# The graph stage's split incidence: low part in bf16 against fp16 rows, transposes two groups ahead woven between the products, mask by ScalarE's sign

## The diff under test

1. The low part of the incidence is stored as bf16 and multiplied with an fp16 copy of the rows (`cur_16`, made by GpSimd at the start) in place of fp32r with fp32r.
2. The transposes of group g+2 stand between the products of group g, one block ahead of each pair of products; what they wait for is waited for at the start of the products. VectorE's `incidence` calls move one group earlier, and `split_hi` and `split_lo` of group g+1 are issued where those of group g were.
3. ScalarE makes the mask (8-bit) and its count in one instruction from the adjacency, Sign(2^60 a - 2^-90), with -1 saturating to 0 in the mask; the sum of signs plus N is twice the count. GpSimd's and VectorE's `mask_of` go.

```diff
@@ -21,7 +22,8 @@
 W_TOP = 2.0 ** 14
 H_TOP = 2.0 ** 15
 X_SCALE = 256.0
-LEAST = 2.0 ** -126
+MASK_SCALE = 2.0 ** 60
+MASK_BIAS = -(2.0 ** -90)
 
 
 def is_static(v):
...
@@ -113,9 +115,10 @@
         with ExitStack() as st1:
             cur_f = sb("cur_f", [P, 2, XCH, D], F32, st1)
         w_parts = sb("w_parts", [P, 2, W], F16, st2)
-        mask = sb("mask", [P, 2, N], BF16, st2)
+        mask = sb("mask", [P, 2, N], U8, st2)
         inc_hi = sb("inc_hi", [P, 2, GW], F32R, st2)
-        inc_lo = sb("inc_lo", [P, 2, GW], F32R, st2)
+        inc_lo = sb("inc_lo", [P, 2, GW], BF16, st2)
+        cur_16 = sb("cur_16", [P, JC, D], F16, st2)
         stats = sb("stats", [P, 2, XCH, 6], F32, st2)
         mom = sb("mom", [P, 2, XCH, 2], F32, st2)
         sdev = sb("sdev", [P, 2, XCH], F32, st2)
...
@@ -777,6 +774,7 @@
 
             for c in range(NT // XCH):
                 pool.wait_ge(cur_hi_ready, c + 1)
+                nc.gpsimd.tensor_copy(cur_16[:, c * XCH:(c + 1) * XCH, :], cur_f[:, c % 2, :, :]).then_inc(cur_16_ready, 1)
                 nc.gpsimd.tensor_tensor(cur[:, c * XCH:(c + 1) * XCH, 1, :], cur_f[:, c % 2, :, :],
                                         cur32[:, c * XCH:(c + 1) * XCH, 0, :], ALU.subtract).then_inc(cur_ready, 1)
 
...
@@ -788,13 +786,6 @@
                     nc.gpsimd.tensor_tensor(w_parts[:, 1, cols], w_in[:, which, cols], w_parts[:, 0, cols], ALU.subtract
                                             ).then_inc(w_parted, 1)
 
-            def mask_of(t, u, g):
-                wait_apart(pool, inc_ready, (t - 2) * GROUPS + g + 1)
-                if g == 0:
-                    wait_apart(pool, adj_loaded[u % 4], (t // 4 + 1) * 16 if is_static(t) else (t - u % 4) * 4 + 16)
-                nc.gpsimd.tensor_scalar(mask[:, u % 2, g * GW:(g + 1) * GW], adj_t[:, u % 4, g * GW:(g + 1) * GW],
-                                        LEAST, 0.0, ALU.min, ALU.max).then_inc(mask_ready_pool, 1)
-
             def epilogue(t, u):
 
                 pool.wait_ge(part_ready, t + 1)
...
@@ -854,14 +841,18 @@
                                      ).then_inc(cur_hi_ready, 1)
 
             def count(t, u, g):
-                wait_mask(act, t, g)
-                m = mask[:, u % 2, g * GW:(g + 1) * GW]
-                nc.scalar.activation(m, m, ACT.Copy, scale=1.0 / LEAST, accum_out=cnt4[:, u % 2, g:g + 1]).then_inc(count_ready, 1)
+                if g == 0:
+                    act.wait_ge(adj_loaded[u % 4], (t // 4 + 1) * 16 if is_static(t) else (t - u % 4) * 4 + 16)
+                if not is_static(t) or t >= 2:
+                    act.wait_ge(inc_ready, (t - 2) * GROUPS + g + 1)
+                cols = slice(g * GW, (g + 1) * GW)
+                nc.scalar.activation(mask[:, u % 2, cols], adj_t[:, u % 4, cols], ACT.Sign, bias=mask_bias[:, 0:1], scale=MASK_SCALE,
+                                     accum_out=cnt4[:, u % 2, g:g + 1]).then_inc(count_ready, 1)
 
             def sqrt_count(t, u):
 
                 act.wait_ge(cnt_ready, t + 1)
-                nc.scalar.activation(root[:, u % 2:u % 2 + 1], cnt[:, u % 2:u % 2 + 1], ACT.Sqrt, bias=eps_head[:, 0:1]
+                nc.scalar.activation(root[:, u % 2:u % 2 + 1], cnt[:, u % 2:u % 2 + 1], ACT.Sqrt, bias=eps_head[:, 0:1], scale=0.5
                                      ).then_inc(root_ready, 1)
 
             def split_hi(t, u, g):
...
@@ -957,34 +948,36 @@
             ln_apply(2)
             ln_root(3)
             ln_apply(3)
+            split_hi(0, 0, 0)
 
             def step(t, u, i):
                 start = is_static(t) and t == 0
                 behind = lambda k: not is_static(t) or t >= k
                 ahead = lambda k: not is_static(t) or t + k < NT
                 for g in range(GROUPS):
-                    split_hi(t, u, g)
+                    if g + 1 < GROUPS:
+                        split_hi(t, u, g + 1)
+                    elif ahead(1):
+                        split_hi(t + 1, u + 1, 0)
                     if start and g <= 1:
                         for c in (2 * g + 4, 2 * g + 5):
                             ln_root(c)
                         for c in (2 * g + 4, 2 * g + 5):
                             ln_apply(c)
-                    if start and g == 2:
+                    if start and g == 0:
                         for q in range(GROUPS):
                             count(1, 1, q)
+                    if g == 0 and ahead(1):
+                        sqrt_count(t + 1, u + 1)
                     if g == 0 and behind(1):
                         add_half(t - 1, u - 1)
-                        if ahead(1):
-                            count(t + 1, u + 1, GROUPS - 1)
-                    if g >= 1 and ahead(2) and not start:
-                        count(t + 2, u, g - 1)
-                    if start and g == 3:
-                        for q in range(GROUPS - 1):
-                            count(2, 2, q)
+                    if ahead(2) and not start:
+                        count(t + 2, u + 2, g)
+                    if start and g >= 2:
+                        for q in range(2):
+                            count(2, 2, 2 * g - 4 + q)
                     if g == 1 and behind(2):
                         high(t - 2, u - 2)
-                    if g == 2 and ahead(1):
-                        sqrt_count(t + 1, u + 1)
                     if g == 2 and behind(1):
                         root_variance(t - 1, u - 1)
                         store(t - 1, u - 1)
...
@@ -1040,12 +1036,6 @@
                 for k in range(half, XCH):
                     nc.vector.tensor_scalar(cur_f[:, c % 2, k, :], x_in[:, c % 4, k, :], mom[:, c % 2, k, 0:1],
                                             rstd[:, c % 2, k:k + 1], ALU.subtract, ALU.mult).then_inc(cur_f_ready_dve, 1)
-
-            def mask_of(t, u, g):
-                if g == 0:
-                    dve.wait_ge(adj_loaded[u % 4], (t // 4 + 1) * 16 if is_static(t) else (t - u % 4) * 4 + 16)
-                nc.vector.tensor_scalar(mask[:, u % 2, g * GW:(g + 1) * GW], adj_t[:, u % 4, g * GW:(g + 1) * GW],
-                                        LEAST, 0.0, ALU.min, ALU.max).then_inc(mask_ready, 1)
 
             def head_scale(t, u):
                 b = u % 2
...
@@ -1155,53 +1143,69 @@
             incidence(0, 0, 0)
             ln_norm(3)
             incidence(0, 0, 1)
+            ln_stats(4)
+            incidence(0, 0, 2)
+            split_lo(0, 0, 0)
 
             def step(t, u, i):
                 start = is_static(t) and t == 0
                 behind = lambda k: not is_static(t) or t >= k
                 ahead = lambda k: not is_static(t) or t + k < NT
+
+                def next_lo(g):
+                    if g + 1 < GROUPS:
+                        split_lo(t, u, g + 1)
+                    elif ahead(1):
+                        split_lo(t + 1, u + 1, 0)
+
                 for g in range(GROUPS):
-                    if start and g <= 1:
-                        for c in (2 * g + 4, 2 * g + 5):
-                            ln_stats(c)
-                    split_lo(t, u, g)
-                    if start and g <= 1:
-                        incidence(t, u, g + 2)
-                        for c in (2 * g + 4, 2 * g + 5):
-                            ln_norm(c)
-                    if start and g == 1:
-                        for q in range(GROUPS):
-                            mask_of(1, 1, q)
                     if start:
+                        if g == 0:
+                            ln_stats(5)
+                            next_lo(g)
+                            incidence(0, 0, 3)
+                            ln_norm(4)
+                            ln_norm(5)
+                            head_scale(1, 1)
+                        if g == 1:
+                            ln_stats(6)
+                            ln_stats(7)
+                            next_lo(g)
+                            head_scale2(1, 1)
+                            ln_norm(6)
+                            ln_norm(7)
+                            incidence(1, 1, 0)
                         if g == 2:
-                            degree(t, u)
-                            head_scale(1, 1)
+                            next_lo(g)
+                            degree(0, 0)
+                            incidence(1, 1, 1)
                         if g == 3:
-                            head_scale2(1, 1)
-                            degree2(t, u)
-                            incidence(1, 1, 0)
-                            incidence(1, 1, 1)
+                            next_lo(g)
+                            degree2(0, 0)
+                            incidence(1, 1, 2)
                         continue
+                    if g == 0 and ahead(1):
+                        head_scale(t + 1, u + 1)
+                    next_lo(g)
                     if g == 0:
                         if u == 3 or (u == 1 and (not is_static(i) or i >= 1)):
```

(70 more changed lines are left out.)

## What the kernel has to compute

```python
def _L0_gnn_ref(cur, incidence_m):
    mask = incidence_m > 0
    head = mask.astype(incidence_m.dtype)
    head = head / jnp.maximum(jnp.sqrt(jnp.sum(head * head, axis=-1, keepdims=True)), EPS)
    inc = incidence_m + head
    edge_fea = inc @ cur
    edge_degree = jnp.sum(inc, axis=-1, keepdims=True)
    return edge_fea / edge_degree
...
x = x + _L0_gnn_ref(_layernorm(x, axis=-1), adj)      # adj: 4096 x 4096, nonnegative, sparse
x = x + moe_ffn(_layernorm(x, axis=-1))               # 8 experts, top 2
```

## Where the time went without the edit

| what | value |
|---|---|
| time, median of 3 (lowest to highest) | 1009.74 us (1007.8 to 1011.22) |
| the profiled execution: time, span | 1009.86 us, 1008.0 us |
| busy: PE, DVE, ACT, POOL | 914.4, 670.1, 613.7, 532.2 us |
| the chain of waits: PE, DVE, ACT | 86%, 7%, 2% of the span |
| 150 to 450 us: PE busy, DVE busy, ACT busy, POOL busy | 300.0, 262.1, 223.9, 180.4 us of 300 |
| granted TensorE clock, 0 to 30, 30 to 60, 150 to 450 us | 1.00, 0.80, 1.00 |

### Profiler output for the unedited kernel

The page is one execution under the profiler, slowest core; times in us unless marked ns, Lnnn a source line. Parts: engine busy times, 40 slices in busy tenths (PEclk is TensorE's granted clock), DMA queues, the critical chain, the costliest instruction groups (busy, mean ns, idle before and its releaser), DMA issues.

```text
span 1008.0 us, 23376 instructions
## 1 busy us (share of the span) xinstructions
PE 914.4 (91%) x7205; PEld 820.3 (81%) x7206; DVE 670.1 (66%) x1214; ACT 613.7 (61%) x1057; POOL 532.2 (53%) x461
## 2 busy tenths in 40 slices
PE   0689999999999999999996259999999999999994
PEld 0579999899999999999996148888898898898883
DVE  6967888888988888888888934344344444444431
ACT  5677777776777767777655125554554565565450
POOL 3444576555665656756545023555555555465553
PEclk9889999999999999999998559999999999999997
DMA  6745756557665566565435737333233233233322
GB/s 218 289 174 195 280 203 255 186 211 270 222 241 203 197 261 252 221 220 189 165 111 200 269 140 264 74 49 53 42 53 53 42 49 52 48 47 53 49 37 31
DMA packets 56522, 155.44 MB, mean 154 GB/s; under 512 B 9696, under 2 KB 43808, under 8 KB 48160
## 3 DMA queue, kind: packets, MB, share of 16 engines
q1 hardware_dynamic: 32944, 127.28, 34.1%
q0 software_dynamic: 13824, 19.18, 12.1%
q10 hardware_dynamic: 9712, 8.44, 2.5%
HBM read 119.88 MB, written 35.00 MB: 154 GB/s over the span
## 4 chain that ended last, share of the span: by engine, by line
PE 86%; DVE 7%; issue 2%; ACT 2%; DMA 2%; POOL 0%; SPq 0%; POOLq 0%; DVEq 0%; ACTq 0%
PE acc_ps L1264 22%; PE h_ps L505 19%; PE y_ps L520 18%; PE acc_ps L1269 12%; PE tr_ps L1249 11%; PE xt_ps L490 2%; PE lg_ps L1293 1%; DMA adj_tiles<-in_adj_dram 1%; DVE lane_hot L413 1%; DVE adj_tiles L1064 1%; PE ep_ps L1284 1%; ACT mask L859 1%; DVE half_val L410 1%; DVE half_hot L406 1%; PE ep_ps L1300 1%
## 5 line engine op out<-in xcount | busy, mean ns | idle before, releaser
L1264 PE MATMUL acc_ps<-cur,inc_hi 128*128 128x512 f32 x1024 | 371.5, 400 | 2.6 <-DVE inc_lo L1079 2.6
L1269 PE MATMUL acc_ps<-cur,inc_lo 128*128 128x256 f32 x1024 | 292.0, 290 | 5.3 <-DVE inc_lo L1079 5.3
L551 ACT ACTIVATE h_f<-h_ps,b_scaled,relu_scale 128x256 f32<-128x256 f32 x288 | 142.3, 558 | 184.5 <-PE h_ps L505 184.5
L1264 PEld LDWEIGHTS acc_ps<-cur,inc_hi 128*128 128x128 f32 x1024 | 194.5, 190 | 40.9 <-DVE inc_lo L1079 3.0
L1064 DVE SCALAR_TENSOR_TENSOR adj_tiles<-mask,rinv,adj_tiles 128x1024 f32<-128x1024 bf16 x128 | 204.5, 1598 | 0.0
L1269 PEld LDWEIGHTS acc_ps<-cur,inc_lo 128*128 128x128 f32 x1024 | 195.6, 191 | 7.1 <-DVE inc_lo L1079 5.8
L1079 DVE TENSOR_TENSOR inc_lo<-tr_ps,inc_hi 128x1024 fp32r<-128x1024 f32 x128 | 156.0, 1219 | 65.5 <-ACT inc_hi L870 65.3
L505 PE MATMUL h_ps<-x_t,w_resident 128*128 128x256 f16 x1728 | 196.7, 274 | 1.9 <-DVE x_t L589 1.0
L520 PE MATMUL y_ps<-w_resident,h_hl 128*128 x1728 | 194.4, 273 | 0.0
L603 DVE TENSOR_TENSOR h_hl<-h_f,h_hl 128x1024 f16<-128x1024 f32 x72 | 88.2, 1225 | 156.8 <-ACT h_hl L558 156.8
L505 PEld LDWEIGHTS h_ps<-x_t,w_resident 128*128 x1728 | 170.0, 98 | 23.0 <-issue 2.3
(11 more groups left out here) (137 smaller groups left out, 693.4 us busy)
## 6 DMA issues: line engine op xcount, KB each, us to landing
adj_tiles<-in_adj_dram SPq DMA_DIRECT2D x32, 2048.0 KB, 7.7
w_in<-in_L_ffn_w_dram SPq DMA_DIRECT2D x16, 1024.0 KB, 8.0
split_weights<-w_parts SPq DMA_DIRECT2D x16, 1024.0 KB, 5.9
w_resident<-split_weights SPq DMA_DIRECT2D x8, 2048.0 KB, 9.0
x_in<-in_x_dram SPq DMA_DIRECT2D x8, 512.0 KB, 5.3
x_res<-in_x_dram SPq DMA_DIRECT2D x32, 128.0 KB, 7.5
out_dram<-x ACTq DMA_DIRECT2D x32, 128.0 KB, 1.7
expert_inputs<-xhl ACTq DMA_DIRECT2D x32, 128.0 KB, 1.8
```

Source lines behind the costliest of these rows:

```text
L551: nc.scalar.activation(h_f[:, f, :], h_ps[:, f, :], ACT.Relu, bias=b1s[:, bass.ds(e, 1), f], scale=ch[:, bass.ds(e, 1)]).then_inc(relu_rea ...
L1264: return nc.tensor.matmul(acc, inc_hi[:, g % 2, j * P:(j + 1) * P], cur[:, jc, :, :].rearrange("p h d -> p (h d)"), start=(jc == 0), stop= ...
L1269: return nc.tensor.matmul(acc[:, 0:D], inc_lo[:, g % 2, j * P:(j + 1) * P], cur[:, jc, 0, :], start=False, stop=False)
```

## Measured

Run time went up by 2.4%.

The change makes the kernel slower: 1034.65 us (1033.52 to 1035.87, 4 runs) against 1010.02 us before in the same comparison, a ratio of 1.0245 with a 95% interval of 1.0226 to 1.0264. The profiled execution has a span of 1032.4 us, 24.4 us more than before.

The account below looks back on a forecast made before the run. TensorE was taken to bound the graph stage: 34 us gained from 15.6 to 14.5 us a tile, mostly lost to a new wait (15.2 to 15.6), plus 6 us from masks and 3 at the start: 1000 us, range 972 to 1026.

Parts of the forecast that it names:

- the price of a woven transpose: Graph stage, TensorE: a woven transpose costs 0.06 us instead of 0.13, a triple 0.41, a group 3.3 instead of 3.8.
- TensorE alone at 14.5 us a tile: Graph stage: without waits, TensorE needs 14.5 us a tile instead of 15.6, giving back about 34 us; doubted as reachable.
- the wait at 0.9 us on top: Start of the products: waiting for VectorE's low part and incidence brings a tile from 14.5 to 15.2 to 15.6 us.
- The chain: Between groups of products: high part 1.01, low part 1.22, incidence 1.28 to 1.64, with handoffs and restart near 4.1 us.
- what the forecast added as a supplement: VectorE in the graph stage: `residual` and `scale_weights` stand between the parts and add about 0.8 us a tile.
- a saving of 0.2 us a tile: Graph stage: GpSimd's masks go, incidence stays nearer 1.28 us; 0.2 us for each of 31 tiles, 6 us.
- The start: Kernel start: VectorE drops its masks there, which saves 3 us.
- The forecast's path to 1025 us: Graph stage: ScalarE takes up the high part late, adding 0.4 us per group pair, 0.8 us a tile: 1025 us.

## Afterwards

### Why the prediction was wrong

**The main cause.** The change makes TensorE wait, before each group of products, for an incidence that VectorE begins only after the low part of the next group. Where VectorE has one more operation between the two, the incidence comes too late: at 37 of 74 groups, 14.7 us in 300, which is 0.79 us a tile. That wait is the whole loss in the tiles. With the wait moved into the middle of the products (and the transposes into their second half, a weaving that costs TensorE no less: 3.68 us a group against 3.64), the 31 tiles went from 500.7 to 477.5 us (480.2 before the change) and the kernel from 1034.65 to 1014.22 us. With VectorE's order turned round and TensorE left as changed, it took 1021.91 us. What is left of the loss beside the tiles is the start and the time after the tiles: the first tile's products end 2.2 us later, and what follows the last takes 1.7 us more.

**The step that failed is the price of a woven transpose.** The forecast gave it 0.06 us, on the ground that its weight load would be hidden under the high product, and took 0.13 us for one in a block. The load was hidden: it ran from 302.74 to 302.88 under a product that had begun at 302.63, and was over 0.06 us before the transpose began. But the transpose cost about what it costs in a block. With the low part in fp32r the woven triple took 0.460 us and the pair alone 0.347, so 0.11 us; with the low part in bf16 it took 0.455 and the pair 0.36, so 0.10 us. And the 0.13 was an eighth of the 1.04 us of a merged row of eight, which holds the whole 0.27 us of the last one; from start to start they are 0.109 us apart. A group of products with transposes is then 8 x 0.455 = 3.64 us and not 3.3.

**What that does to the sum.** The forecast had TensorE alone at 14.5 us a tile and the wait at 0.9 us on top, 15.4. In the middle of the stage a tile took 16.25 us, of which 0.79 were waits, so TensorE alone took 15.46: the wait came at about its forecast size, but on top of work that had hardly shrunk (15.55 us before). Over the 31 tiles 16.15 us were measured against 15.4, 23 us of the miss. Another 3 us are that the forecast counted its gain from 15.6 us a tile, while the 31 tiles of the kernel before took 15.49. The forecast's prices could have been tried on the kernel before: four groups of 3.8 us and 1.25 us of epilogue matmuls are 16.4 us, more than the 15.6 from which it started.

**The chain was named rightly, but its length only in the sum.** The forecast had the high part, the low part and the incidence in a row from the end of one group's products to the start of those after the next, 4.1 us with handoffs in every group, plus 0.8 us a tile for the small operations in it. The parts took 1.02, 1.23 and 1.28 us, and the whole 3.65 to 3.71 us; at that length TensorE never waited, since its own work for two groups, epilogue matmuls included, is 7.7 us and one group of products and this chain are 7.35. It waited only where the residual of the tile before (`residual`) or the scaling of expert weights (`scale_weights`) stood in the chain and made it 4.3 to 4.5 us, so what the forecast added as a supplement is the whole wait. That this follows from these operations is read from the trace, where the 37 late starts and the 37 such groups are the same; moving them alone was not run. That the wait came near 0.9 us is in part luck, a chain too long and a saving of 0.2 us a tile against each other.

**The mixed types bring next to nothing on TensorE.** The load of the low part's weights fell from 189 to 100 ns, and the time did not follow. With the low part put back in fp32r in the changed kernel, the triple took 0.460 us instead of 0.455; with the transposes put back in a block, the bf16 and fp16 pair took 0.36 us against 0.347 in fp32r. The Trainium skill, TensorE: Matmul & The Clock Gate, section "Weight-path perf modes — Fast Weight Load (FWL) and DoubleRow", says that the fast load is on for 128 weights of a type other than FP32. The trace agrees on the loads, 100 against 189 ns; in this kernel 89 ns less of load brought at most 5 ns a triple.

**The start was forecast 3 us sooner and came 2.2 us later.** VectorE's masks did go, but GpSimd makes an fp16 copy of each chunk of rows, about 1.04 us seven times and 1.39 once, ahead of the subtraction that the next chunk and the first products wait for. Without these copies tile 0's products ended 1.1 us sooner than before the change, so the forecast had the sign right for the rest and left the copies out.

**ScalarE was not the way to the slow side.** The forecast's path to 1025 us was a ScalarE that takes up the high part late. In the trace ScalarE stands idle 71.6 of 300 us ahead of the high part, waiting for the products, before 65 of 74 of them: it was ready and the products were late.

**What stays open.** The 1.7 us after the last tile (2.5 to 2.9 us in the four experiments) were not traced to a cause, and the sign mask was never run alone; the run at 477.5 us shows only that the tiles with it are no slower than before. What takes 0.11 us in a transpose of 128 columns was not isolated.

### What to carry to other kernels

Looking further ahead on one engine moves the deadline of whatever feeds it: before weaving, write down for each group what its first instruction now waits for, and in which order the feeding engine does that and its other duties. With two buffers, two groups can't take less than one group's own work plus that chain. Here a chain of 3.7 us beside 3.64 us of products cost nothing, and one more operation in it, which made it 4.3 to 4.5 us, cost 0.2 to 0.5 us each time; put the wait as late as the first instruction that needs it, and it may cost nothing. Price a matmul by the distance between two starts, never by the duration of a row, merged or single, and add the prices up for the kernel before first: they must give its measured time. A hidden load is a gain only where the load is what the next instruction waits for.

### What the runs showed of the hardware that was not expected

A transpose of a 128 x 128 fp32 block took 0.109 us from start to start in a block of eight, and 0.10 to 0.11 us between two products, with its weight load hidden. A product of 256 fp32r columns is little different from that (0.117 us from its start to the next in the kernel before, a 512-column and a 256-column product together 0.347 us).

The order of pairs decides a hundredth of a microsecond either way: bf16 weights on fp16 columns cost about 0.01 us more a pair than fp32r in a plain sequence and 0.005 us less a triple once a transpose stands ahead. So with these types weaving does gain a little: with no wait of TensorE left, two tiles in the middle of the stage took 31.0 us with woven transposes and 31.4 with transposes in a block, against 31.1 before the change.

VectorE's incidence, which reads two operands from SBUF, took 3.21 us when it began 0.02 us behind a GpSimd subtraction of 2.15 us, and 1.28 us by the median. That is nearly the sum of the two (2.13 + 1.28 = 3.41). In the changed kernel it went the other way round:

```profile
299.18 0.68 POOL L799 TENSOR_TENSOR xhl<-xn,xhl 128x256 f16<-128x256 f32 x1 [4.13 <-ACT xhl L884]
299.23 1.70 DVE L1054 SCALAR_TENSOR_TENSOR adj_tiles<-mask,rinv,adj_tiles 128x1024 f32<-128x1024 uint8 x1
299.81 3.13 POOL L786 TENSOR_TENSOR w_parts<-w_in,w_parts 128x1024 f16<-128x1024 f32 x1
...
304.53 2.14 POOL L786 TENSOR_TENSOR w_parts<-w_in,w_parts 128x1024 f16<-128x1024 f32 x1 [1.59 <-ACT w_parts L922]
```

A GpSimd subtraction that began at 299.81, inside the incidence of 299.23 to 300.93, took 3.13 us instead of 2.14. And that incidence had itself begun 0.05 us behind a smaller GpSimd subtraction and took 1.70 us instead of 1.28, which made the wait shown above longer. The Trainium skill, SBUF — State Buffer, section "SBUF: two separate sides", describes the port pair of the two engines as an exclusive lock held for a whole instruction. The trace agrees nearly: who came second took 1.93, 0.99 and 0.42 us more, with 2.13, 1.12 and 0.63 us of the other left to run. So moving an operation on VectorE can put it behind one of GpSimd's, and with the incidence first the tiles gained 13.0 us where the later wait gained 23.2.
